# A two-layer cross-attention kernel: V0 ahead of M on TensorE, both V evictions and q's first narrowing moved up, and the reciprocals' read issued ahead of the turned loads

**Trace summary.** How to read it: one execution, slowest core, us unless ns; L and a number is a source line. 1 busy time by engine, 2 the same in 40 slices (tenths; PEclk the granted TensorE clock), 3 DMA queues, 4 the chain that set the end, 5 groups by cost and what they waited for, 6 DMA issues and landing times.

```text
span 474.9 us, 18171 instructions
## 1 busy us (share of the span) xinstructions
PE 426.3 (90%) x7712; PEld 314.5 (66%) x7712; DVE 321.6 (68%) x578; ACT 278.3 (59%) x644; POOL 270.9 (57%) x260
## 2 busy tenths in 40 slices
PE   4798899899998999999998999999999899999992
PEld 1676667667676776767676677767667676776750
DVE  6555676667677676676766677576766767776765
ACT  8565655556656565665655565664656566565440
POOL 3344656464656656566663765667366465747570
PEclk9999999899999999999999999999999999999995
DMA  5643434445454455545445354444635444453322
GB/s 208 230 163 104 165 136 164 150 141 189 156 178 159 140 197 162 194 149 172 154 149 199 126 212 160 157 160 136 230 123 207 139 165 162 154 179 118 120 73 88
DMA packets 29383, 75.60 MB, mean 159 GB/s; under 512 B 4408, under 2 KB 8632, under 8 KB 29304
## 3 DMA queue, kind: packets, MB, share of 16 engines
q1 hardware_dynamic: 29304, 74.46, 45.2%
HBM read 51.70 MB, written 10.42 MB: 131 GB/s over the span
## 4 chain that ended last, share of the span: by engine, by line
PE 65%; DMA 12%; issue 10%; DVE 7%; ACT 2%; POOL 2%; SPq 1%; POOLq 0%; DVEq 0%
DMA rbs<-kept 12%; PE sc L923 11%; PE pv L945 6%; PE misc L819 5%; PE misc L854 5%; PE dn L956 5%; PE misc L829 5%; PE sc L931 5%; PE misc L820 4%; PE misc L821 4%; DVE Vz L686 4%; PE mx L913 2%; PE mx L909 2%; POOL mex L400 2%; PE misc L838 2%
## 5 line engine op out<-in xcount | busy, mean ns | idle before, releaser
L400 POOL TENSOR_TENSOR mex<-nmx,i2b 128x512 bf16<-128x512 bf16 x128 | 138.6, 1104 | 108.0 <-DVE nmx L701 108.0
L537 ACT ACTIVATE PT<-sc,nb 128x256 f32<-128x256 f32 x256 | 109.1, 475 | 106.7 <-PE sc L931 106.3
L701 DVE TENSOR_REDUCE nmx<-mx 128x8 bf16<-128x512 f32 x128 | 82.3, 685 | 22.6 <-PE mx L913 21.4
L923 PE MATMUL sc<-Qz,ks 64*64 64x128 f32 x2048 | 71.5, 278 | 1.5 <-DVE nmx L701 1.5
L923 PEld LDWEIGHTS sc<-Qz,ks 64*64 64x64 f32 x2048 | 55.9, 134 | 14.2 <-issue 14.2
L413 POOL TENSOR_TENSOR Odl<-On,Odh 128x512 fp32r<-128x512 f32 x30 | 38.3, 1275 | 34.4 <-DVE Odh L730 34.4
L956 PE MATMUL dn<-PT,third 128*32 128x128 f32 x1024 | 40.2, 274 | 7.7 <-issue 7.7
L945 PEld LDWEIGHTS pv<-PT,Vz 128*32 128x32 f32 x2048 | 31.6, 109 | 22.5 <-ACT PT L537 12.1
L281 POOL TENSOR_TENSOR Gl<-G,Gh 128x512 fp32r<-128x512 f32 x30 | 37.8, 1282 | 9.8 <-DVE Gh L737 9.8
L945 PE MATMUL pv<-PT,Vz 128*32 128x64 f32 x2048 | 42.2, 222 | 0.5 <-ACT PT L537 0.5
L408 POOL TENSOR_TENSOR R<-R,Y 128x512 f32<-128x512 f32 x30 | 38.3, 1278 | 5.6 <-DVE R L612 5.6
(11 more groups left out here) (110 smaller groups left out, 804.0 us busy)
## 6 DMA issues: line engine op xcount, KB each, us to landing
G<-g_in SPq DMA_DIRECT2D x16, 512.0 KB, 3.8
XT<-xT_in SPq DMA_DIRECT2D x16, 512.0 KB, 3.6
GT<-gT_in SPq DMA_DIRECT2D x16, 512.0 KB, 4.7
Qz<-qs SPq DMA_DIRECT2D x64, 128.0 KB, 2.6
X<-x_in SPq DMA_DIRECT2D x16, 512.0 KB, 3.5
maskb<-mask_in SPq DMA_DIRECT2D x16, 512.0 KB, 4.3
rbs<-kept SPq DMA_DIRECT2D x31, 256.0 KB
y_out<-R SPq DMA_DIRECT2D x15, 512.0 KB, 3.3
```

Source lines behind the costliest of these rows:

```text
L400: nc.gpsimd.tensor_tensor(mex[:, n % 2, r], nmx[:, n % 2, r, :, None].to_broadcast([C, 2 * HR, CH]), i2b[:, None, :].to_broadcast([C, 2 * ...
L537: nc.scalar.activation(PT[:, n % 2, c].rearrange("p (r a) q -> p r (a q)", r=RG), SC[:, :, C * c:C * c + C], ACT.Exp, bias=nb[:, col:col + ...
L701: nc.vector.tensor_reduce(nmx[:, n % 2, r, :], MX[r][:].rearrange("p (h k) -> p h k", k=CH), AX_X, ALU.max, negate=True).then_inc(mx_taken, 1)
L923: pe.matmul(SC[o, r, C * c:C * c + C], ks[k, par, tokens(s, c)], slots(Qz[par][k, :, tokens(s, c)], e), start=(c == 0), stop=False, skip_g ...
```

**Starting point.**

| | before |
|---|---|
| median of 3 runs | 480.75 us (476.28 to 483.67) |
| the profiled execution: its own time | 476.75 us |
| the profiled execution: span | 474.9 us |
| mean granted TensorE clock | 0.986 |
| TensorE matmul busy | 426.3 us (90%) |
| VectorE busy | 321.6 us (68%) |
| ScalarE busy | 278.3 us (59%) |
| GpSimd busy | 270.9 us (57%) |
| chain that ended last: TensorE, DMA, issue, VectorE | 65%, 12%, 10%, 7% |

**Task.**

```python
# B, C, T, H = 16, 128, 1024, 8 ; g = ctx_4096 ; D = C // H = 16 ; chunks of 64 tokens
def xca(q, k, v):                     # layer 0: attention over the 16 channels of a head
    attn = softmax(einsum('bhni,bhnj->bhij', q, k) * scale)
    return einsum('bhnd,bhde->bhne', v, attn)            # heads joined again by the caller
res_p2r = xca(x.T @ wq_rgb.T,   g.T @ wk_point.T, g.T @ wv_point.T) @ proj_p2r.T
res_r2p = xca(g.T @ wq_point.T, x.T @ wk_rgb.T,   x.T @ wv_rgb.T)   @ proj_r2p.T
y = (x.T + res_p2r).T + (g.T + res_r2p).T

# layer 1: q, k and v are all g; tokens attend within their chunk of 64
qh, kh, vh = g.T @ Wq.T + bq, g.T @ Wk.T + bk, g.T @ Wv.T + bv
scores = einsum('bnqhd,bnkhd->bnhqk', qh, kh) / sqrt(D) + where(mask > 0, 0, -1e9)
out = softmax(scores) @ vh                               # per head and chunk
out = (out @ W_out.T + b_out).T * mask + y
out = (out - mean(out, tokens)) * rsqrt(var(out, tokens) + 1e-5)
```

**Patch.**

`V0` goes ahead of `M` in stage 0 on TensorE, and so ScalarE evicts `V0` ahead of `M`. VectorE evicts `V0` ahead of `mask_rows`, and `V1` ahead of `normalise(before(at), 1)`. ScalarE narrows q's first half to bf16 right after evicting it, in stage 1 and no longer in stage 2. SyncE issues the read of the second half's reciprocals ahead of the turned loads of the next batch, which wait for `M`.

```diff
-PLACE = {0: ["bo", "M", "V0", "k0", "k1"], 1: ["A", "V1", "q0", "S"], 2: ["QA", "wo0", "q1", "wo1", "PM"], 3: ["y0", "y1"]}
+PLACE = {0: ["bo", "V0", "M", "k0", "k1"], 1: ["A", "V1", "q0", "S"], 2: ["QA", "wo0", "q1", "wo1", "PM"], 3: ["y0", "y1"]}
@@ SyncE, body
                 if back:
                     keep_recips(before(at), 1)
+                    load_recips(before(at), 1)
                 if at.b() >= 0 and has_front(at):
                     wait_use(sp, misc_ready, at, "M", 1)
                     load_turned(at.b(1))
-                if back:
-                    load_recips(before(at), 1)
@@ ScalarE, body
                 exps(at, 0, 0, 1, 2, 3)
+                if more:
+                    evict_v(at, 0)
                 layer0(at, "M")
                 if more:
-                    evict_v(at, 0)
                     evict_k(at, 0)
...
                 if more:
                     evict_q(at, 0)
+                    narrow_q(at, 0)
                 layer0(at, "S")
...
                 exps(at, 2, 2, 3)
                 if more:
-                    narrow_q(at, 0)
                     narrow_q(at, 1)
@@ VectorE, body
                 if more:
+                    front(at, "V0")
                     mask_rows(at)
-                if more:
-                    front(at, "V0")
...
                 maxima(at, 2)
+                if more:
+                    front(at, "V1")
                 if back:
                     normalise(before(at), 1)
-                if more:
-                    front(at, "V1")
                 layer0(at, "S")
```

**Estimate beforehand.** TensorE, busy for 90% of the span, was taken to set the pace; gains of 10.6 + 6.5 + 5.7 = 22.8 us, less 2 us for new waits, gave 480.75 - 20.75 = 460.0 us, range 453 to 470.

**Outcome.** New time over old: 0.944, so faster.

| | before | after |
|---|---|---|
| median | 478.51 us (475.06 to 483.67, 4 runs) | 450.36 us (449.41 to 451.84, 4 runs) |
| the profiled execution: time, span | 476.75 us, 474.9 us | 451.84 us, 450.0 us |
| TensorE busy; span less busy | 426.3 us; 48.6 us | 422.4 us; 27.6 us |
| mean granted clock | 0.986 | 0.989 |

The ratio of after to before is 0.944, with a 95% interval of 0.936 to 0.952.

A forecast was written before the change was run, and what follows sets the result against it.

The forecast's parts named there:

- S: TensorE's layer-0 product waits for VectorE's V1 copy behind normalise; V1 first gains 10.6 of 14.4 us, 3.8 left.
- denominators: TensorE's dn in stage 2 waits for ScalarE's narrowing of q; one cast moved to stage 1 gains about 6.5 of 7.7 us.
- second k product: TensorE's k1 in stage 0 waits for V0's eviction; with M between, V0 has 1.8 us more, nearly all 5.7 us goes.
- new losses: 2 us taken off for small new waits: G of the second batch needed sooner, stage 1's exponentials with less slack.
- The places of the three waits: TensorE idles at three places in steady batches, once each in 15 batches: 14.4 + 7.7 + 5.7 = 27.8 us.
- The earlier read alone would have cured it too: Claim that the reciprocals' earlier read alone also cures the layer-0 product's wait; both edits share the 10.6 us, not adding.
- V0 ahead of M takes the second k product's wait away: Stage 0 on TensorE: M between V0 and k1 gives V0's eviction 1.8 us more; nearly all 5.7 us goes.
- The forecast's way to no gain: Extra ScalarE cast delays layer 0's exponentials and QA; batches give back about 1.2 of 1.5 us, 476 us; within 2%: 0.08.

**Why the forecast missed by a little, and what made the kernel faster.**

The kernel went from 478.51 to 450.36 us; the forecast was 460.0, with a range of 453 to 470. The main cause is that TensorE, which paces this kernel, lost nearly all of three waits that came once in every batch: the layer-0 product S waiting for VectorE's copy of V1 (14.4 to 3.9 us), the denominators waiting for ScalarE's narrowing of q (7.7 to 0.2 us), and the second k product waiting for V0's copy (5.7 us to none). Of the profiled pair's 24.9 us, 21.0 are less time without a matmul. Term by term, in us:

| term | forecast | the profiled pair |
|---|---|---|
| S | 10.6 | 10.5 |
| denominators | 6.5 | 7.5 |
| second k product | 5.7 | 9.4 |
| stretch at half clock in the kernel before | none | 1.6 |
| new losses | -2 | -4.1, which is what is left |
| sum | 20.8 | 24.9 |

- **The step that failed: the price of the second k product.** The forecast took it as 5.7 us at most, the wait in the list. The traces show 9.4: from the start of the first k product's last part over two starts it was 1.06 us in an ordinary batch and is 0.47, summed over 15 batches 16.3 and 6.9 us. A wait in the list begins at the end of the matmul before it, and matmuls in a row overlap, so the wait had cost the overlap too. Kernels that differ in this agree: 26.64 us a batch with everything but V1's move, against 27.24 with q's narrowing alone, is 0.60 us where the list had 0.38. The overlap regained, with the clock below, is also why TensorE's busy time fell, from 426.3 to 422.4 us, for the same work.
- **Terms left at nothing or too small.** The clock was not in the sum. After a wait of S of 1.78 us the clock of the kernel before fell to half, and the batch took 29.32 us instead of 27.75. The new losses were 4.1 us, not 2: three single waits of 1.0, 0.7 and 0.7 us, and for the rest single batches of 26.3 to 26.6 us where the ordinary ones take 26.1.
- **What held.** The places of the three waits and what ends each. With V1's move alone the kernel gained 9.95 us, with q's narrowing alone 7.46, so these two sizes and their causes are shown. V0's move alone could not show its own, as said below.
- **The starting point.** The forecast subtracted from 480.75 us, a median of three runs between 476.28 and 483.67, while the rows that it summed were those of an execution of 476.75 us. With one more run the median was 478.51, and later sets of runs of the same kernel gave 474.46 and 474.15. Starting from the profiled execution would have given 456 us. The granted clock goes with much of this spread: in the later sets the runs of 471.32 to 473.49 us had 0.989 to 0.993, those of 475.12 to 476.38 had 0.979 to 0.988, and those of 479.57 and 480.10 had 0.979 and 0.976. For the three runs of the forecast only the profiled execution's clock is on record, so that a lower clock made the 483.67 us is likely and not shown. The 9.64 us between 460.0 and 450.36 are thus: 4.16 in which the profiled pair differs from the forecast gain, 2.24 by which the median of before moved, and 3.24 by which the two medians lie further apart than the profiled pair. The foot of the range, 7 us below the forecast, was missed by 2.64 us: with the terms as measured, or with 476.75 us to start from, it would have lain below the result.
- **"The earlier read alone would have cured it too": wrong.** With the early read alone the kernel took 471.66 us against 474.46, and S still waited 11.2 us. S waited 0.78 us a batch with the early read, as it had in ten batches without it. The read need not be late for normalise to be in the way: ahead of V1's copy it takes a slot of 0.69 us, or 1.15 us when GpSimd spreads the maxima at the same time. Nor was the transfer slow only for standing behind the two 512 KB loads: where its landing shows, it came 5.9 to 7.5 us after its issue behind them (in the kernel before), 5.7 to 5.9 ahead of them (with everything but V1's move), and 3.8 in a last batch, which has no such loads. The two edits are not two ways to one gain. V1's move removes the order's cost in each batch; the early read removes the tail, and guards what else stands behind normalise.
- **V0 ahead of M takes the second k product's wait away: right only in company.** The forecast had this wait end for nothing, and did not follow what M releases. SyncE held the reciprocals' read behind two 512 KB loads that wait for M, so a later M makes the read later. With V0 ahead as the only edit the kernel took 511.59 us against 474.46: S waited 37.8 us instead of 14.4, and the mean clock fell to 0.946. With the whole change except the early read, it took 458.68 and 0.969 of the kernel before beside it, with 10.7 us of wait at QA. With everything except V1's move, it took 456.16, a ratio of 0.962. The full change had 0.944, but in another group of runs, where the kernel before took 4.4 us more, so the differences of 8.3 and 5.8 us in time are rough. The traces agree in kind: an ordinary batch takes 26.1 us in full, 26.64 without V1's move, and mostly 26.6 to 28.7 without the early read. So the early read is what makes V0's place harmless, and both guards are needed for the full gain. The forecast's way to no gain was more ScalarE work ahead of QA; QA has no wait at all in the kernel after, and the real danger was the other one.
- The Trainium skill, in "DMA: Bandwidth & Descriptors" (Anatomy of one DMA — SWDGE (gpsimd) path), says that a semaphore wait of a transfer happens on the issuing sequencer, ahead of dispatch. The traces agree: in the kernel before, M ended at 247.01 us, SyncE issued the turned loads at 247.04 and 247.41 and the read at 247.89, although the reciprocals had been sent to DRAM at 244.27, and such a transfer lands after 2.2 us in the median.

**What to carry to other kernels.**

When a product is moved on the pacing engine, list everything that its completion releases, transfers in the issuing engine's order above all: a transfer that waits for nothing itself is still held by the one ahead of it. An operation that waits for a transfer belongs behind those that TensorE waits for, and two remedies for one wait should be priced one by one, since the transfer's lateness and the operation's own length are different costs. Where products run in a row, price a wait from start to start of the matmuls around it, since the list leaves out the overlap that the wait breaks. Sum the rows against the time of the execution that they come from, and look for stretches of lowered clock behind long waits, since a wait can cost more than its own length.

**What the runs showed of the hardware.**

- Waits of TensorE of 1.8 to 3.8 us, in kernels otherwise 85 to 90% busy, could be followed by a granted clock of 0.5 (1.2 of 2.4 GHz), mostly with TensorE busy again by then: one of three in the kernel before (1.78 us), and 12 of 14 with V0 alone ahead of M, where the mean clock was 0.946 instead of 0.986. A wait of 2.12 us and one of 2.44 were not followed by it. Such a stretch mostly made its batch about 1.6 us longer.
- Matmuls of 512 f32 columns that followed each other without a wait started 0.23 us apart, though each lasted 0.40 us. One that waited 0.36 us started 0.76 us after the one before it, and the next 0.30 after that: 0.59 us lost, not 0.36.
- A VectorE multiply of two 128x512 f32 tiles took 0.69 us alone. Started while a GpSimd multiply of 1.04 us ran, it ended 0.55 us after that multiply's end and so took longer the earlier it started: 1.15, 1.29 and 1.49 us where it started 0.60, 0.74 and 0.94 us ahead of that end. GpSimd's next multiply, if it began meanwhile, took 1.49 us instead of 1.04. Where VectorE's started at the very end of GpSimd's, as in the kernel after, neither was longer. The Trainium skill, in "SBUF — State Buffer" (SBUF: two separate sides), describes a pair of ports that VectorE, with two inputs in SBUF, and GpSimd can only hold in turn, for a whole instruction. These times agree with it in the main: the later of the two waits, though VectorE's ends 0.55 us after GpSimd's and not its full 0.69.
